# Where VectorE reads three operands from: far one-hots and spread rows in PSUM, memory rows as the moving operand

**Profiler page.** The page is one execution under the profiler, slowest core; times in us unless marked ns, Lnnn a source line. Parts: engine busy times, 40 slices in busy tenths (PEclk is TensorE's granted clock), DMA queues, the critical chain, the costliest instruction groups (busy, mean ns, idle before and its releaser), DMA issues. The chain is left out here.

```text
span 27799.5 us, 373742 instructions
## 1 busy us (share of the span) xinstructions
PE 22252.2 (80%) x110888; PEld 18756.6 (67%) x110888; DVE 18389.6 (66%) x38886; ACT 10973.8 (39%) x18916; POOL 16581.7 (60%) x12518
## 2 busy tenths in 40 slices
PE   8968888888888886444698885888876988957998
PEld 6757777777777774112487773778754887837888
DVE  5546666666666663896777774877756787744443
ACT  2336666666666652354223332233332233330000
POOL 2238888888888861000477770777743777716776
PEclk9979999999999987555555556555555555565555
DMA  0012212222222210000132220222211332303333
GB/s 23 11 33 37 37 37 37 37 37 37 37 37 37 37 27 21 6 1 8 56 90 86 86 84 20 87 87 86 86 54 47 90 88 85 88 22 93 103 103 96
DMA packets 673580, 1509.56 MB, mean 54 GB/s; under 512 B 224402, under 2 KB 301207, under 8 KB 671388
## 3 DMA queue, kind: packets, MB, share of 16 engines
q0 software_dynamic: 524288, 1116.47, 16.6%
q1 hardware_dynamic: 148252, 380.32, 4.1%
HBM read 1482.72 MB, written 6.95 MB: 54 GB/s over the span
## 5 line engine op out<-in xcount | busy, mean ns | idle before, releaser
L2219 POOL DMA_INDIRECT fm_ring<-in_table,fm_rowsT x8192 | 8769.2, 1070 | 3573.4 <-issue 2390.6
L1569 POOL DMA_INDIRECT f_from_src<-source_table,f_src_row x4096 | 7148.7, 1745 | 1331.0 <-issue 1313.0
L1819 PE MATMUL bank<-f_spread,f_is_low 128*128 128x320 f32 x32768 | 5501.8, 331 | 1174.9 <-DVE f_spread L1701 1174.0
L2414 DVE SCALAR_TENSOR_TENSOR fm_acc<-fm_spread,fm_wt,fm_acc 128x1024 f32<-128x1024 f32 x4064 | 5002.6, 1282 | 1881.7 <-ACT fm_spread L2570 1733.6
L1819 PEld LDWEIGHTS bank<-f_spread,f_is_low 128*128 128x128 f32 x32768 | 5316.5, 206 | 1237.8 <-issue 1237.8
L2733 PEld LDWEIGHTS bank<-fm_mix,fm_ring 128*128 128x128 f32 x16384 | 4449.0, 321 | 1064.4 <-DMA fm_ring<-in_table,fm_rowsT 452.7
L2733 PE MATMUL bank<-fm_mix,fm_ring 128*128 128x8 f32 x16384 | 4386.1, 341 | 381.3 <-DMA fm_ring<-in_table,fm_rowsT 337.0
L2735 PE MATMUL bank<-fm_mix,fm_ring 128*128 128x8 f32 x16384 | 4574.0, 353 | 0.0
L2735 PEld LDWEIGHTS bank<-fm_mix,fm_ring 128*128 128x128 f32 x16384 | 4322.2, 322 | 0.0
L1755 ACT ACTIVATE f_is_low<-f_apart,f_one 128x512 fp32r<-128x512 f16 x4096 | 2963.6, 724 | 2222.6 <-PE bank L1819 1782.2
L2570 ACT ACTIVATE fm_spread<-bank 128x512 f32<-128x512 f32 x4096 | 2218.5, 594 | 3092.4 <-PE bank L2779 2222.8
(11 more groups left out here) (388 smaller groups left out, 26190.5 us busy)
## 6 DMA issues: line engine op xcount, KB each, us to landing
f_low_row<-dst_bits SPq DMA_DIRECT2D x256, 512.0 KB
f_high_row<-dst_bits SPq DMA_DIRECT2D x256, 512.0 KB
fm_ring<-in_table,fm_rowsT POOLq DMA_INDIRECT x8192
g_adj<-in_adj SPq DMA_DIRECT2D x64, 1024.0 KB, 5.2
f_from_src<-source_table,f_src_row POOLq DMA_INDIRECT x4096
fm_stacked<-fm_parts SPq DMA_DIRECT2D x96, 64.0 KB, 2.0
f_w<-in_experts_w SPq DMA_DIRECT2D x4, 1152.0 KB
out<-x_resident SPq DMA_DIRECT2D x1, 4096.0 KB, 16.2
```

The source lines that it names most:

```text
L1569: pool.indirect_dma_start(out=from_src[k][:, c, :], out_offset=None, in_=scratch[0][:, :], in_offset=bass.IndirectOffsetOnAxis(ap=src_row[ ...
L1819: last = pe.matmul(region(b), is_low[r][:, b * P:(b + 1) * P], spread[c // TOGETHER % 2][:, q, c % TOGETHER, :, :].rearrange("p h f -> p ( ...
L2219: pool.indirect_dma_start(out=ring[k % RING][:, j, :], out_offset=None, in_=io["table"][:, :], in_offset=bass.IndirectOffsetOnAxis(ap=rows ...
L2414: dve.scalar_tensor_tensor(out=acc[w % 2][:, cc, :], in0=spread[n % AHEAD][:, :], scalar=wt[:, c, d:d + 1], in1=acc[w % 2][:, cc, :], op0= ...
```

**Starting point.**

- median of 3 runs: 27,763.92 us
- profiled execution, its time: 27,801.31 us
- its span: 27,799.5 us
- TensorE busy: 22,252.2 us (80%)
- TensorE weight load busy: 18,756.6 us (67%)
- VectorE busy: 18,389.6 us (66%)
- GpSimd busy: 16,581.7 us (60%)
- ScalarE busy: 10,973.8 us (39%)
- mean granted TensorE clock: 0.686

**Reference program.**

```python
def _L0_ffn_ref(...):                     # layer 2: edge-routed experts, 524,288 edges
    e = leaky_relu(a_src[src] + a_dst[dst], 0.2)
    ee = exp(e - e_max[dst])
    denom = segment_sum(ee, dst)
    msg = h[src] * alpha[:, :, None]
    agg = segment_sum(msg, dst)           # 4 weights + 16 features = 20 values per edge
    ...

def _L1_ffn_ref(...):                     # layer 4: tropical
    t = max(xx[:, None, :] + Wt[None, :, :], axis=-1) + bt      # 512 outputs, max over 128 features
    trop = s * max(t * sl_cvx + of_cvx) + (1 - s) * min(t * sl_ccv + of_ccv)
    classical = gelu(xf @ Wc + bc); g = sigmoid(xf @ Wg + bg)
    return (g * trop + (1 - g) * classical) @ Wd + bd

def _L3_ffn_ref(...):                     # layer 8: product-key memory, 8 heads, 16 rows per head and token
    kv_scores, indices = _pk(x, Wq_pk, pk_keys)
    k = einsum('bnhk,bnhkd->bnhd', kv_scores, keys_table[ind])
    v = einsum('bnhk,bnhkd->bnhd', kv_scores, values_table[ind])
    ...                                   # causal attention of q with k, v, then Wo
```

**Patch.** In the edge stage `is_high` moves from SBUF to a PSUM bank, and the two lookup banks of the destination values become one. In the tropical layer ScalarE's copies are gone: TensorE writes half rows into a ring of three PSUM banks, and VectorE takes four 512-wide maxima per unit from them. In the memory layer the gathered rows become the moving operand (256 columns), and `mix` the weights (32 columns, zeros beside the 8 that a token uses); the sums of 16 tokens accumulate in one bank, ScalarE copies them out, TensorE turns them and ScalarE places them. The miscellaneous bank is shared with the query bank, `work` lies in the memory of `same`, and `mix` is made in eighths of a tile.

```diff
-                is_high = [sbl(f"is_high{k}", [P, BATCH, FAR]) for k in range(2)]
-                look, ad_bank = core.bank[4:6], core.bank[6:8]
+                look, ad_bank = core.bank[4:6], core.bank[6]
+                is_high = [core.bank[7][:, k * BATCH * FAR:(k + 1) * BATCH * FAR].rearrange("p (c h) -> p c h", h=FAR)
+                           for k in range(2)]
...
-    QUARTERS = 4
+    QUARTERS = 8
...
-    AHEAD = 2
+    AHEAD = 3
...
-        cast, misc = core.bank[5:7], core.bank[7]
+        cast, misc = core.bank[5:8], q_bank
...
                 def maxima(n):
                     w, d = n // D, n % D
-                    dve.wait_ge(s_spread, START + 2 + n * 2 + 2)
-                    for cc in range(TOGETHER):
...
-                            dve.scalar_tensor_tensor(out=acc[w % 2][:, cc, :], in0=spread[n % AHEAD][:, :],
-                                                     scalar=wt[:, c, d:d + 1], in1=acc[w % 2][:, cc, :],
-                                                     op0=ALU.add, op1=ALU.max).then_inc(s_max, 1)
+                    for g in range(2):
+                        dve.wait_ge(s_cast, START + n * 2 + g + 1)
+                        row = cast[(n * 2 + g) % AHEAD][:, :]
                         for cc in range(TOGETHER):
                             c = w % PASSES * TOGETHER + cc
+                            best_so_far = acc[w % 2][:, cc, g * NODES:(g + 1) * NODES]
...
+                                dve.scalar_tensor_tensor(out=best_so_far, in0=row, scalar=wt[:, c, d:d + 1],
+                                                         in1=best_so_far, op0=ALU.add, op1=ALU.max).then_inc(s_max, 1)
...
-                def copies(n):
-                    act.wait_ge(s_max, START + n * TOGETHER + TOGETHER)
-                    for g in range(2):
-                        act.wait_ge(s_cast, START + n * 2 + g + 1)
-                        act.activation(spread[n % AHEAD][:, g * NODES:(g + 1) * NODES], cast[g][:, :],
-                                       ACT.Copy).then_inc(s_spread, 1)
...
                 def casts(n):
...
                     for g in range(2):
-                        pe.wait_ge(s_spread, START + n * 2 + g + 1)
-                        pe.matmul(cast[g][:, :], row, stacked[:, d // ROWS, g * NODES:(g + 1) * NODES],
+                        i = n * 2 + g
+                        if i >= AHEAD:
+                            pe.wait_ge(s_max, START + (i - AHEAD + 1) * TOGETHER)
+                        pe.matmul(cast[i % AHEAD][:, :], row, stacked[:, d // ROWS, g * NODES:(g + 1) * NODES],
                                   start=True, stop=True).then_inc(s_cast, 1)
...
                 def mix_rows(T, k):
...
                     for j in range(GROUP):
-                        token = (k * GROUP + j) % QTOKENS
-                        at = token * H
-                        w = mix[Q % 2][:, token, :]
-                        pe.matmul(kv_bank[:, at:at + H], ring[k % RING][:, j, 0:D], w, start=True, stop=True)
-                        at += QTOKENS * H
-                        last = pe.matmul(kv_bank[:, at:at + H], ring[k % RING][:, j, D:KV], w, start=True, stop=True)
+                        last = pe.matmul(kv_bank[j * STRIP:(j + 1) * STRIP, 0:KV], mix[Q % 2][:, k % QROUNDS, j, :],
+                                         ring[k % RING][:, j, :], start=(k % TURNS == 0), stop=(k % TURNS == TURNS - 1))
                     last.then_inc(s_acc, 1)
...
+                def flip(n):
+
+                    pe.wait_ge(s_kept, START + n + 1)
+                    q_free("flip", n)
+                    for half in range(2):
+                        last = pe.transpose(q_bank[:, half * P:(half + 1) * P], summed[:, half * P:(half + 1) * P],
+                                            core.ident[:, :])
+                    last.then_inc(s_qw, 1)
...
+                def keep(n):
+
+                    act.wait_ge(s_acc, START + (n + 1) * TURNS + RING)
+                    if n:
+                        act.wait_ge(s_qw, START + uses["flip", n - 1] + 1)
+                    act.activation(summed[:, :], kv_bank[:, 0:KV], ACT.Copy).then_inc(s_kept, 1)
```

More of the change, by code:

```diff
@@ L1803, in select @@
                                 at = (half * HALF + c) * HEADS
-                                last = pe.matmul(ad_bank[k][:, at:at + HEADS],
+                                last = pe.matmul(ad_bank[:, at:at + HEADS],
                                                  masked[c * P // GROUP][:, c * P % GROUP:c * P % GROUP + P],
@@ L1967, in memory_and_tropical @@
     MIX_AT = {QROUNDS * q - 3: q for q in range(1, QUARTERS)}
+    STRIP = 32
+    TURNS = STRIP // H
+    BATCHES = ROUNDS // TURNS
+    KEEP_AT, FLIP_AT = 0, 1
     FC = io["wt"].shape[1]
@@ L2023, in memory_and_tropical, with batch_of @@
-    m_uses = {}
-    def m_use(*name):
-        m_uses[name] = len(m_uses)
-    if N_PAIRS:
[L2029 to L2040, removed]
+    def batch_of(slot, k, offset):
+        n = slot * BATCHES + k // TURNS - 1
+        return n if k % TURNS == offset and 0 <= n < NT * BATCHES else None
@@ new lines, in memory_and_tropical, with use, chunk_uses, meuses @@
+    uses = {}
+    def use(*name):
+        uses[name] = len(uses)
+    def chunk_uses(w, s):
+        j, p = (w - 1) * CHUNKS + s // PIECES, s % PIECES
+        if p == 0:
+            if j:
+                use("out", j - 1)
+            use("classic", j)
+        if p == PIECES - 1:
+            use("gate", j)
+    def meuses(slot, k):
+        if batch_of(slot, k, FLIP_AT) is not None:
+            use("flip", batch_of(slot, k, FLIP_AT))
+        if k in QUERY_AT and slot >= 1:
+            use("query", slot - 1, QUERY_AT.index(k))
+        if k in VALUE_AT and slot >= 1:
+            use("value", slot - 1, VALUE_AT.index(k))
+        if k == TURN_AT and slot + 1 < NT:
+            use("turn", slot + 1)
+        if k == NORM_AT and slot + 2 < NT:
+            use("norm", slot + 2)
+        if k in PROJECT_AT and slot + 2 < NT:
+            use("pk", slot + 2, PROJECT_AT.index(k))
@@ new lines, in trop_step @@
+    def trop_step(n):
+        d = n % D
+        return (d + 1) // STEP - 1 if (d + 1) % STEP == 0 else None
+    if NT:
+        use("norm", 0), use("pk", 0, 0), use("pk", 0, 1)
+    if N_PAIRS:
+        use("tokens", 0, 0), use("tokens", 0, 1)
+    for slot, k, units, tail in schedule():
+        if slot is not None:
+            meuses(slot, k)
+        for n in units:
+            w, s = n // D, trop_step(n)
+            if s is not None and w:
+                chunk_uses(w, s)
+                if w % 2 and w // 2 + 1 < N_PAIRS and s in TURN_STEPS:
+                    use("tokens", w // 2 + 1, TURN_STEPS.index(s))
+        for s in tail:
+            chunk_uses(WALKS, s)
@@ L2143, in memory_and_tropical @@
             same, row_f = sb("same", [P, K, CAND]), sb("row_f", [P, H, K])
+            work = [same[:, :, :].rearrange("p k c -> p (k c)")[:, p * NK:(p + 1) * NK] for p in range(2)]
             total, weight = sb("total", [P, H]), sb("weight", [P, H, K])
             rowsT, weightT = [sb(f"rowsT{b}", [P, P], U32) for b in range(2)], sb("weightT", [P, P])
-            mix = [sb(f"mix{b}", [P, QTOKENS, H]) for b in range(2)]
+            mix = [sb(f"mix{b}", [P, QROUNDS, GROUP, STRIP]) for b in range(2)]
+            summed = sb("summed", [P, KV])
             ring = [sb(f"ring{r}", [P, GROUP, KV]) for r in range(RING)]
@@ L2157, in memory_and_tropical @@
             stacked = sb("stacked", [SPLITS * ROWS, BLOCKS, WIDE], BF16)
-            spread = [sb(f"spread{r}", [P, WIDE]) for r in range(AHEAD)]
             acc = [sb(f"acc{k}", [P, TOGETHER, WIDE]) for k in range(2)]
@@ L2298, in finals @@
                     dve.wait_ge(s_final, START + base + 6)
+                    dve.wait_ge(s_rank, START + (T * H + sum(at <= final_at[h] for at in RANK_AT)) * RANK)
                     dve.tensor_tensor(same[:, :, :], places[:, :].unsqueeze(1).to_broadcast([P, K, CAND]),
@@ L2334, in mix_quarter @@
                         dve.wait_ge(s_acc, START + (Q - 1) * QROUNDS + RING)
-                    dve.tensor_tensor(mix[Q % 2][:, :, :],
-                                      weightT[:, q * QTOKENS:(q + 1) * QTOKENS].unsqueeze(2).to_broadcast([P, QTOKENS, H]),
-                                      head_mask[:, :].unsqueeze(1).to_broadcast([P, QTOKENS, H]), ALU.mult).then_inc(s_mix, 1)
+                    shape = [P, QROUNDS // TURNS, GROUP, H]
+                    now = weightT[:, q * QTOKENS:(q + 1) * QTOKENS].rearrange("p (a b j) -> p b a j", b=TURNS, j=GROUP)
+                    for b in range(TURNS):
+                        dve.tensor_tensor(mix[Q % 2][:, b:QROUNDS:TURNS, :, b * H:(b + 1) * H],
+                                          now[:, b, :, :].unsqueeze(3).to_broadcast(shape),
+                                          head_mask[:, :].unsqueeze(1).unsqueeze(1).to_broadcast(shape), ALU.mult
```

(59 more changed lines are left out.)

100 lines of the change are left out of this document (43 added, 57 removed).

**Forecast.** TensorE was to bound the edge stage and VectorE the maxima alone; -740 + 165 - 550 + 50 - 50 = -1,125 us took 27,764 to about 26,640 us, range 26,000 to 27,250.

**After the run.** Faster: a run takes 7.9% less time than it did.

The changed kernel took 25,579.5 us (median of 4 runs, 25,572.4 to 25,597.72) against 27,763.44 us (4 runs) before: ratio 0.9213, 95% interval 0.9197 to 0.9229, 2,184 us less. The forecast was 26,640 us with a range of 26,000 to 27,250: the direction held, the gain was nearly twice the 1,125 us expected.

| stretch | before | after | difference | forecast |
|---|---|---|---|---|
| edge stage, first to last gather | 8,474 | 7,091 | -1,383 | -740 |
| maxima alone, first to last | 1,421 | 1,542 | +121 | +165 |
| merged stages 1, 2, 3, first to last maximum | 3,167 + 3,165 + 3,167 | 2,838 + 2,839 + 2,841 | -982 | -500 |
| last stage, first to last gather | 2,619 | 2,614 | -5 | -50 |

The account below looks back on a forecast made before the run.

Parts of the forecast that it names:

- Edge stage: PSUM one-hots unblock GpSimd's gathers; TensorE becomes the bound, 33.2 to about 30.3 us per batch, 256 batches: -740 us.
- some 8: In the edge stage, us of 33.2 per 16-column batch expected to go from GpSimd once spread products stop blocking gathers.
- Stalls: In the edge stage, some stalls on top of TensorE's 28.5 us busy per batch, giving about 30.3 us.
- Maxima alone: Tropical stage without lookup, VectorE the bound: four 512-wide operations for two 1,024-wide, 2.74 us per unit for 2.41: +165 us.
- Merged stages: Three stages of lookup with maxima: 1.51 to 1.42 us per token, -550 us; rounds without gathers give back 50.
- The gathers in the merged stages: Where lookup runs with maxima, the unblocked gather would allow about 1.32 us per token, against 1.51 before.
- The ring of PSUM banks: Where lookup runs with maxima, tighter coupling than three units of buffer gave; 1.42 us per token taken.
- Last stage: Final stage, memory lookup alone without maxima: -50 us.
- The way to the other side: PSUM operands do not free the gathers, halved maxima cost some 660 us: about 28,150 us; chance of slower 0.05.

**Why the prediction was right in direction and wrong in size.**

The main cause of the gain, as foreseen, is that the spread products no longer hold up GpSimd's gathers in the edge stage. With the far one-hots put back in SBUF alone, the kernel took 26,947.6 us instead of 25,579.5: 1,368 of the 2,184 us gained. The Trainium skill says in "SBUF — State Buffer", section "Who interferes with whom", that a VectorE instruction with two SBUF inputs contends with a GpSimd instruction that reads SBUF, and one with at most one SBUF input, outside the two-port modes, does not. The trace agrees: a gather under four products with both inputs in SBUF lasted 6.80 us, gathers under four products with an input in PSUM 0.94 us. The main cause of what the forecast missed is TensorE: its clock came back in the edge stage, and its mixing work nearly went away in the merged ones.

Point by point:

- **Edge stage, -740 us forecast, -1,383 measured. The step that failed: TensorE's busy time per batch, 28.5 us of 33.2, was carried over as the new bound.** The gathers were foreseen well: their mean fell from 1.75 to 1.27 us, 7.6 us per batch of 16, where "some 8" were expected. That TensorE becomes the bound was right as well; its size was not. The 28.5 us held a stretch at half clock: TensorE had stood still for 4.7 us per batch behind the gathers, in the batch that was read its granted clock fell from 1.00 to 0.50, and 32 matmuls took 6.84 us instead of 4.93. With that wait gone the clock stayed at 1.00, TensorE's work took 26.4 us per batch and the batch 27.7 us, not 30.3. With the SBUF operand but only one gather in sixteen issued, the stage ran in 7,060 us at clock 1.00: removing the wait brings the clock back, by either means. The Trainium skill's "TensorE: Matmul & The Clock Gate", section "What's actually happening", says that the clock has just two states and falls to the lower when the engine goes idle; the 0.50 and 1.00 of the batch agree, and the 0.91 of the stage is a mean of the two.
- **Stalls.** The forecast allowed 1.8 us of them per batch; 1.3 us were measured (27.7 less 26.4), one wait per batch for VectorE's one-hots of the lookup (`f_hot`).
- **Maxima alone, +165 forecast, +121 measured.** Four 512-wide maxima were priced at 0.684 us each by a neighbouring operation; they took 0.662 (1,190.1 us for 1,797). The forecast's own 0.33 us a unit makes 169 us for 512 units, and 676 for 2,048, a little more than the 165 and 660 it used.
- **Merged stages, -500 forecast, -982 measured. The step that failed: TensorE was held to stay near 1.2 to 1.35 us per token.** It fell from 1.35 to 0.80. The mixing alone went from 1.08 to 0.24 us: four tokens write to four strips of 32 columns, and their matmuls run beside each other. The strips are the smaller part of what this is worth: with all four tokens in one strip the mixing cost 0.59 us per token (857 us for 1,444), at a higher granted clock (0.85 against 0.64), and the merged stages took only 39 us more each. The rest comes with the new form as a whole, rows as moving operand with half as many matmuls and weight loads of 0.38 us per token instead of 1.20; these parts were not tried one by one. With the old mixing put back alone, the merged stages took 245 us more each and the kernel 26,306.7 us; with the maxima's part put back alone, 141 us more each. The relief of TensorE, which the forecast had counted as next to nothing, is the larger part here. VectorE, busy 0.94 of the time, is the busiest engine now; its 1.26 us per token were foreseen at 1.24.
- **The gathers in the merged stages** were freed as foreseen (1.105 to 0.996 us), but with VectorE reading a fixed SBUF tile instead, and all else as changed, the gather took 1.097 us again and that cost only 118 us per stage.
- **The ring of PSUM banks, one and a half units deep, was to couple the engines more tightly.** No such loss shows: VectorE's idle time before the maxima fell from 374 to 72 us in 2,000, and both parts were needed for it: with the copies back alone it was 222 us, with the old mixing back alone 266 us. The forecast took 1.42 us per token, 0.09 less than the window it read; from first to last gather a token took 1.495 us before and takes 1.335 now, 0.16 less.
- **Last stage, -50 forecast, -5 measured.** GpSimd's own pace is the bound (0.97 us per gather and 0.30 of issue), and no maxima run there; TensorE, busy 0.92 with the old mixing and 0.49 with the new, does not matter.
- **The way to the other side** (operands in PSUM do not free the gathers, 28,150 us) did not happen.

Of the 2,184 us, then, the edge operand brings 1,368; the mixing brings 727 when it alone is undone and the maxima's part 294, net of its loss in the stage of maxima alone. The three come to 2,389, as the last two overlap.

**What to carry to other kernels.**

Where GpSimd issues indirect DMAs on the path, look in the timeline for gathers that end just after a VectorE operation (0.83 us after it here), and move one of that operation's inputs to PSUM: its own time did not change here (1,482 and 1,478 ns). Never carry a busy time over to a faster version without asking at what clock it was taken: if the engine waits in every turn of the loop, part of its work may have run at half clock, and removing the wait gives that back as well. Here a wait of 4.7 us per batch went with such a fall, and the one of 1.3 us that is left does not. When small products are laid into different 32-column strips of TensorE, price them by the busy time that a round adds, not by the time of one record times their number.

**What the runs showed of the hardware that was not expected.**

- Four matmuls of two records each, 32 columns of weights and 256 moving columns in 32-bit floats, took 0.64 us together in four strips at the full clock and 1.91 us in one strip. The Trainium skill's "TensorEngine Tiling (Array Packing)", section "Overview", gives up to 4 times for dimensions of 32 or less; the measured gain of a round is 3.0 times at the full clock and 3.4 at the lower one (1.08 against 3.62 us).
- The granted clock of a merged stage did not follow TensorE's busy share: 0.85 with all four tokens in one strip (busy 0.73 of the time), 0.64 with four strips (busy 0.59), 0.53 with the old mixing (busy 0.92). Why was not tried.
- VectorE's 16-bit `f_hot` operations, one SBUF input each, hold gathers as well: 4.06 us for one that overlapped eight of them (3.25 us). Moving them was not tried.
